# One fused hybrid network: a different order at the state-space join, and attention's first round written into the tail of the first top-1 stage

**Profile.** One profiled execution on the slowest core, in us unless ns is written; L12 is line 12 of the kernel. 1 busy time (PEld: TensorE's weight loads), 2 busy tenths in 40 slices (PEclk: granted clock), 3 DMA queues, 4 the chain that ended last, 5 costly groups with the idle time before them and its releaser, 6 DMA issues. The chain is left out here.

```text
span 2188.8 us, 28413 instructions
## 1 busy us (share of the span) xinstructions
PE 1633.5 (75%) x8355; PEld 968.6 (44%) x8402; DVE 1663.4 (76%) x3350; ACT 1059.2 (48%) x2010; POOL 1094.1 (50%) x875
## 2 busy tenths in 40 slices
PE   5636955899999996965556963897898898884692
PEld 2226941233333334963346941343444344343691
DVE  6985555888888864557885655999999989998564
ACT  4442650566666674637733641444444444431361
POOL 5635751222222013762227745666666666575776
PEclk8755976899999997987867986898898898896896
DMA  8703225333333301231013620000000000000363
GB/s 253 116 1 55 78 74 61 38 43 43 42 43 45 46 2 35 82 99 38 0 42 97 172 57 22 0 1 1 1 1 0 0 0 0 0 0 16 113 170 100
DMA packets 150618, 108.69 MB, mean 50 GB/s; under 512 B 16744, under 2 KB 141936, under 8 KB 150352
## 3 DMA queue, kind: packets, MB, share of 16 engines
q1 hardware_dynamic: 137296, 80.00, 18.5%
q0 software_dynamic: 13184, 27.06, 4.1%
HBM read 42.97 MB, written 44.38 MB: 40 GB/s over the span
## 5 line engine op out<-in xcount | busy, mean ns | idle before, releaser
L1831 POOL TENSOR_TENSOR m_hc<-m_state,bc 128x512 f32<-128x512 f32 x256 | 377.8, 1476 | 218.1 <-DVE m_state L1765 218.1
L1194 DVE TENSOR_REDUCE maxima<-banks 128x1 f32<-128x512 f32 x512 | 320.4, 681 | 48.0 <-remote 24.1
L1688 ACT ACTIVATE banks<-banks,rates 128x512 f32<-128x512 f32 x256 | 168.8, 661 | 338.3 <-PE banks L1526 337.7
L1150 ACT ACTIVATE h_p<-banks 128x512 f32<-128x512 f32 x512 | 274.7, 596 | 114.0 <-PE banks L1044 112.0
L1765 DVE TENSOR_TENSOR_SCAN m_state<-banks,m_drive 128x512 f32<-128x512 f32 x256 | 310.2, 1212 | 23.3 <-ACT banks L1688 20.9
L432 ACT ACTIVATE hid<-banks,slot 128x128 f32<-128x128 f32 x708 | 211.4, 367 | 142.2 <-PE banks L351 142.2
L351 PE MATMUL banks<-xt,slot 128*128 128x128 f32 x1416 | 218.2, 291 | 23.8 <-issue 19.9
L1036 PE MATMUL banks<-ks,qs 128*128 128x512 bf16 x470 | 190.4, 408 | 41.9 <-DMA qs<-nothing 23.1
L1517 PE MATMUL banks<-high,choose 128*128 128x512 f32 x256 | 148.0, 578 | 83.5 <-POOLq L52 43.0
L359 PE MATMUL banks<-slot,hid 128*128 128x128 f32 x1416 | 206.8, 282 | 0.0
L351 PEld LDWEIGHTS banks<-xt,slot 128*128 128x128 f32 x1416 | 191.1, 203 | 31.5 <-issue 27.7
(11 more groups left out here) (630 smaller groups left out, 3204.7 us busy)
## 6 DMA issues: line engine op xcount, KB each, us to landing
xg<-sorted_x SPq DMA_DIRECT2D x38, 256.0 KB
sorted_y<-ys SPq DMA_DIRECT2D x38, 256.0 KB
qs<-part SPq DMA_DIRECT2D x144, 64.0 KB
ks<-part SPq DMA_DIRECT2D x144, 64.0 KB
sorted_x<-zeros SPq DMA_DIRECT2D x3, 1984.0 KB, 15.6
xg<-rows SPq DMA_DIRECT2D x20, 258.0 KB
t1w<-in_t1w SPq DMA_DIRECT2D x16, 256.0 KB, 5.8
yg<-home SPq DMA_DIRECT2D x16, 256.0 KB
```

Source lines behind the costliest of these rows:

```text
L1150: act.activation(f.p[:, slot % 2, j, :], m.bank[5 + item % SHIFTED_BANKS][:, :], ACT.Exp, scale=1.0 / math.sqrt(HD)).then_inc(f.exps, 1)
L1194: dve.reduce_max(f.maxima[:, tile, head:head + 1], m.bank[bank][:, :], AX_X).then_inc(f.ring_read, 1)
L1688: act.activation(m.bank[2 + n % 2][:, :], m.bank[2 + n % 2][:, :], ACT.Exp, scale=f.rates[:, col:col + 1]).then_inc(f.decays, 1)
L1831: pool.tensor_tensor(f.hc[:, n % 8, :], f.state[:, n % 4, :], f.bc[:, now[1] % 2, 1, :], ALU.mult).then_inc(f.weighed, 1)
```

**Starting point.**

| what | value |
|---|---|
| median of 3 runs | 2196.28 us (2196.02 to 3198.2) |
| the profiled execution | 2190.83 us, of which the span of the core 2188.8 us |
| mean granted TensorE clock | 0.843 |
| busy over the span | PE 1633.5 (75%), DVE 1663.4 (76%), ACT 1059.2 (48%), POOL 1094.1 (50%) |

**Reference program.**

```python
x = x + rwkv(layernorm(x))          # a recurrence over the tokens
x = x + top1(layernorm(x))          # 8 experts, each token uses one, hidden size 512
x = x + attention(layernorm(x))     # 16 heads of 8 features, softmax over 512 keys
x = x + top1(layernorm(x))
x = x + laplace(layernorm(x))       # causal attention, one head
x = x + top2(layernorm(x))          # 8 experts, each token uses two, hidden size 256
x = x + mamba(layernorm(x))         # state-space layer: 256 channels x 16 states, scan over the tokens
x = x + top2(layernorm(x))
```

**Change tried.** Two joins are edited; no operation on data is added or left out but for a zero that is read from another tile.

At the state-space join the adds of batches 5 to 7 move to turn 30, behind the whole preparation of batch 0. POOL enters the state-space part between the gathers of batch 4 and batch 5 instead of batch 2 and batch 3, and normalises batch 1 behind the parting of the step sizes (n = 31).

At the first top-1 stage the five functions of attention become generators. Their first round is issued at the end of the top-1 stage, before the barrier, and the rest after it. POOL normalises batch 0 before the third last send. On ACT the fill follows the first round, on DVE the first round precedes the adds of the second part. SP waits for the fill only before the pieces that reach over row 63, which are the last three DMAs of the first half and the like ones of the second. The buffers are allocated in another order, so that `part`, `rest` and `nothing` no longer lie where `yg` and `ys` lie.

```diff
-LATE_ADDS = (4, 6, 13, 14, 15, 20)
+LATE_ADDS = (4, 6, 13, 30, 30, 30)
...
 def sorted_scalar(act, nc, m, s, f, stage):
-    if f.fill:
+    if f.heads:
         act.wait_ge(f.kept, f.base.kept + len(f.groups))
-        act.wait_ge(f.noted, f.base.noted + len(f.chunks) * f.back)
+        act.wait_ge(f.noted, f.base.noted + len(f.chunks))
...
-        heads_fill(act, m, f.fill)
...
 def sorted_vector(dve, nc, m, s, f, stage, last_stage):
     else:
+        if f.heads:
+            f.heads.vector = heads_vector(dve, nc, m, s, f.heads, stage + 1)
+            dve.wait_ge(f.added, f.base.added + len(f.parts[0].batches))
+            next(f.heads.vector)
         for part in f.parts[f.back:]:
             add_part(part)
...
 def sorted_pool(pool, nc, m, s, f, stage):
-            if f.state_space and p == 1 and b == part.batches[1]:
+            if f.state_space and p == 2 and b == part.batches[0]:
                 next(f.state_space.pool)
...
         for g in range(len(f.groups)):
+            if f.heads and g == len(f.groups) - 3:
+                normalise(pool, nc, m, s, (0, 0), stage + 1)
             send_back(g)
+        if f.heads:
+            f.heads.pool = heads_pool(pool, nc, m, s, f.heads, stage + 1)
+            next(f.heads.pool)
...
 def heads_tensor(pe, nc, m, s, f, stage):
-    rounds_unrolled(body)
+    body((0, 0), None, None)
+    yield
+    rounds_unrolled(body, done=1)
 def heads_scalar(act, nc, m, s, f, stage):
-    rounds_unrolled(body)
+    body((0, 0), None, None)
+    heads_fill(act, m, f)
+    yield
+    rounds_unrolled(body, done=1)
 def heads_vector(dve, nc, m, s, f, stage):
     ahead_steps = Steps(dve, f.ahead_steps, 3)
+    body((0, 0), None, None)
+    yield
     dve.memset(f.v[:, :, :, :, :], 0.0).then_inc(f.cleared, 1)
...
 def heads_pool(pool, nc, m, s, f, stage):
     pool.wait_ge(s.normed, BATCHES * stage + 3)
-    pool.memset(f.nothing[:, :], 0.0)
-    pool.memset(f.zero[:, :], 0.0).then_inc(f.stack_cleared, 1)
-    pool.wait_ge(f.stack_cleared, 3)
-    rounds_unrolled(body)
+    pool.memset(f.nothing[:, :], 0.0).then_inc(f.stack_cleared, 1)
+    body((0, 0), None, None)
+    yield
+    rounds_unrolled(body, done=1)
 def heads_sync(sp, nc, m, s, f, stage):
                     if parts[n] == part:
+                        if b[1] == 0 and (pair + 1) * HD > HALF_ROWS:
+                            sp.wait_ge(f.stack_cleared, 3)
                         sp.dma_start(stacked[pair * HD:(pair + 1) * HD, h, heads, :],
...
-    sp.wait_ge(f.stack_cleared, 3)
-    rounds_unrolled(body)
+    body((0, 0), None, None)
+    yield
+    rounds_unrolled(body, done=1)
...
 def mamba_pool(pool, nc, m, s, f, stage):
-            if ahead and ahead[1] and n == 20:
+            if ahead and ahead[1] and n == (20 if now else 31):
                 normalise(pool, nc, m, s, ahead, stage)
...
 # build: each engine's program calls next() on its generator at the end of the stage before attention
+                if n + 1 < len(stages) and stages[n + 1] == HEADS:
+                    heads.tensor = heads_tensor(pe, nc, m, s, heads, n + 1)
+                    next(heads.tensor)
                 between(pe, n)
...
+                elif n + 1 < len(stages) and stages[n + 1] == HEADS:
+                    pool.wait_ge(heads.parted, 1)
+                    credit(pool, s.stage, 1)
+                    pool.wait_ge(s.stage, 4 * (n + 1))
```

More of the change, by code:

```diff
@@ L129, in rounds, with rounds_unrolled @@
         straight(r)
-def rounds_unrolled(body, roles=3):
-    for r in range(BATCHES + roles - 1):
+def rounds_unrolled(body, roles=3, done=0):
+    for r in range(done, BATCHES + roles - 1):
         body(*[(0, r - n) if 0 <= r - n < BATCHES else None for n in range(roles)])
@@ L1250, in less @@
         pool.wait_ge(f.less_rests, count(b, 2, half + 1))
-        pool.tensor_tensor(f.less[:, 1, :], f.less_rest[:, :], f.zero[0:HALF_HEADS, :].to_broadcast([HALF_HEADS, S]), ALU.add).then_inc(f.less_middles, 1)
+        pool.tensor_tensor(f.less[:, 1, :], f.less_rest[:, :], m.zeros[0:HALF_HEADS, 0:1].to_broadcast([HALF_HEADS, S]), ALU.add).then_inc(f.less_middles, 1)
         pool.wait_ge(f.less_middles, count(b, 2, half + 1))
@@ L1264, in body @@
             pool.wait_ge(f.ring_read, value + SCORE_BANKS)
-            pool.tensor_tensor(f.part[:, :, 1, :], f.rest[:, :, :], f.zero[:, :].unsqueeze(2).to_broadcast([P, 2, S]), ALU.add).then_inc(f.middles, 1)
+            pool.tensor_tensor(f.part[:, :, 1, :], f.rest[:, :, :], m.zeros[:, 0:1].unsqueeze(2).to_broadcast([P, 2, S]), ALU.add).then_inc(f.middles, 1)
             pool.wait_ge(f.middles, count(new, 1, 1))
@@ L2010, in heads_buffers @@
     BF16 = mybir.dt.bfloat16
+    f.p, f.v = tmp("h_p", [P, 2, 4, S]), tmp("h_v", [P, 2, TILES, NHEADS, 32])
+    f.less, f.less_rest, f.o = tmp("h_less", [HALF_HEADS, 3, S], BF16), tmp("less_rest", [HALF_HEADS, S]), tmp("h_o", [P, S])
+    f.maxima, f.inverse, f.mean = tmp("maxima", [P, TILES, NHEADS]), tmp("h_inverse", [P, TILES, 4]), tmp("h_mean", [P, TILES, 4, HD])
     f.part, f.rest = tmp("part", [P, 2, 3, S], BF16), tmp("rest", [P, 2, S])
[L2012 to L2015, removed]
     f.nothing = tmp("nothing", [4, S], BF16)
-    f.v = tmp("h_v", [P, 2, TILES, NHEADS, 32])
     f.qs_words, f.ks_words = (tmp(n, [P, NHEADS * S])[:, :] for n in ("qs", "ks"))
@@ L2173, in experts_plan @@
             f.xs, f.yd = m.rows[f.turn] if f.back else m.xs, m.yd
-            f.fill = heads if HEADS in stages and stages.index(HEADS) == n + 1 else None
+            f.heads = heads if HEADS in stages and stages.index(HEADS) == n + 1 else None
             lanes = BATCHES * TILES * top
@@ L2309, in _ @@
                     sorted_sync(sp, nc, m, s, plans[n][0])
+                if n + 1 < len(stages) and stages[n + 1] == HEADS:
+                    heads.sync = heads_sync(sp, nc, m, s, heads, n + 1)
+                    next(heads.sync)
                 if kind == HEADS:
-                    heads_sync(sp, nc, m, s, heads, n)
+                    next(heads.sync, None)
             last = plans[-1][0]
@@ L2329, in _ @@
                         do(pe)
-                if stages[n] == MAMBA:
+                if stages[n] == HEADS:
+                    next(heads.tensor, None)
+                elif stages[n] == MAMBA:
                     next(mamba.tensor, None)
@@ L2348, in _ @@
                 arrived(act, stages[n], n)
-                if stages[n] == MAMBA:
+                if stages[n] == HEADS:
+                    next(heads.scalar, None)
+                elif stages[n] == MAMBA:
                     next(mamba.scalar, None)
@@ L2355, in _ @@
                     next(mamba.scalar)
+                if n + 1 < len(stages) and stages[n + 1] == HEADS:
+                    heads.scalar = heads_scalar(act, nc, m, s, heads, n + 1)
+                    next(heads.scalar)
                 between(act, n)
@@ L2373, in _ @@
                     vector(dve, nc, m, s, f, n, n + 1 == len(stages))
+                elif stages[n] == HEADS:
+                    next(heads.vector, None)
                 elif stages[n] == MAMBA:
@@ L2393, in _ @@
                 arrived(pool, stages[n], n)
-                if stages[n] == MAMBA:
+                if stages[n] == HEADS:
+                    next(heads.pool, None)
+                elif stages[n] == MAMBA:
                     next(mamba.pool, None)
@@ L2397, in _ @@
                     run(pool, nc, m, s, f, n)
-                if n + 1 < len(stages) and stages[n + 1] not in (TOP1, TOP2, MAMBA):
+                if n + 1 < len(stages) and stages[n + 1] not in (TOP1, TOP2, MAMBA, HEADS):
                     normalise(pool, nc, m, s, (0, 0), n + 1)
```

**Predicted.** No engine is busy throughout; PE stands still at two joins, before attention and before the state-space scan. Join 17.7 plus tail 11.6 make 29.3 us, so 2196.28 becomes 2167.0 us, range 2157 to 2181.

**After the run.** New time over old: 0.9833, so faster.

The changed kernel takes **2159.47 us** (median of 4 runs, 2154.19 to 2160.43) beside 2196.15 us for the kernel before on the same chip (median of 4, one of which, at 3198.2 us, is a slow run that the ratio leaves out). The ratio is **0.9833, 95% interval 0.9811 to 0.9855**: 1.7% less. The profiled execution took 2159.51 us (span 2157.5), 31.3 us less than that of before; the medians differ by 36.7.

A forecast was written before the change was run, and what follows sets the result against it.

The forecast's parts named there:

- POOL's wait at the join: Before the state-space scan, POOL's wait before L173 shrinks from 22.6 to about 2 us; moved gathers slow nothing.
- The join's sum: State-space join: preparation starts at the logarithm's end, 24 adds come last in 8.64 us, PE starts 17.7 us earlier.
- The port lock: State-space join: by the skill's full blocking the adds take 10.2 us, gain 16.0; the row's half cost was taken.
- The start of the stacking: Top-1 tail: SP starts stacking at 311.7 instead of 323.31, 11.6 us earlier; POOL's last send ends at 306.2.
- The landing: Top-1 tail: the 19 stacking DMAs keep their 22.4 us, so the first score comes at 334.1, 11.6 us earlier.
- Its two bounds, 8.5 and 18.4: Tail's gain in us: 8.5 if remaining fetches must land before the stacking does, 18.4 if landing took no time.
- The covers: Top-1 tail: ACT's fill ends at 322.3, costing next to nothing; clearing v ends at 327.3, 6.8 before the score.
- The sum: Both joins together: 17.7 + 11.6 = 29.3 us, between 24.5 and 37.7, giving 2167.0 us.
- The landing is quicker in the tail: Rival, top-1 tail: landing shortens until clearing v binds, 36.1 us gained in all, 2160.2 us; chance 0.12.
- The fill did not hold the stacking: Rival, top-1 tail: ACT's fill holds the stacking, 3 us are left there, 2175.6 us; chance 0.17.
- POOL used its idle time: Rival, state-space join: gathers do not use POOL's idle time, join gives 12, in all 23.5, 2172.8 us; chance 0.04.
- low clock: Rival, attention: 100 us at the low clock, 0.54 us lost for each us, make 2221 us; chance 0.04.

The follow-up runs named there:

- e1: The kernel before with only the three edits at the state-space join, without the tail's edits: 2173.72 us, ratio 0.9908 to the kernel before.
- e6: The changed kernel with POOL's new places but the late adds back at their old turns: 2156.31 us, ratio 0.9834 to the kernel before.
- e7: The changed kernel with only batch 7's add at turn 30, batches 5 and 6 at their old turns: 2151.16 us, ratio 0.9817 to the kernel before.
- e3: The changed kernel, but SP waits for all fetches to land before it stacks: landing 21.4 us, total 2159.03 us in a single execution.
- e8: e3 with one more 256 KB fetch issued behind SP's wait and not waited for: landing 17.65 us, total 2166.31 us in a single execution.
- e4: The changed kernel, but ACT's fill stands before the first round as in the kernel before: landing 21.4 us, first score at 343.17; no total given.
- e5: The changed kernel with the late adds at turn 30 but POOL's order as in the kernel before: 2171.65 us in one execution.

**Why the prediction was right, and where it was not.**

- **POOL's wait at the join.** Right: 1.73 us, about 2 forecast. The moved gathers were counted at nothing beside the expert groups; e1, which moves them and nothing ahead of them, has the join's first add 2.7 us earlier than the kernel before, not later.
- **The join's sum.** Right: 17.76 us measured, 17.7 forecast. L1754 starts with the logarithm, the low part ends the chain, and 24 adds follow. They took 8.19 us, forecast 8.64. What it left unsaid is that the two edits pull against each other: it priced the way that the change takes, and e6 and e7 show that the adds of batches 5 and 6 needn't have left their place.
- **The port lock, weighed against the row.** The sum by the rule that the forecast cites from the Trainium skill (10.2 us) was too long for the 24 adds, and the row nearly right on the size (8.64 for 8.19), but the rule holds for single wide instructions (below).
- **The start of the stacking.** Right: 311.55, forecast 311.7. POOL's last send ended at 306.03, forecast 306.2.
- **The landing.** This is the term that was mis-sized. The step read "The landing binds, and with it the bytes keep their length: 311.7 + 22.4 = 334.1". The landing did bind, but took 16.8 us: the tail gave 17.34 us, not 11.6. The forecast took the length from the same 19 DMAs in the trace, but there no transfer was in flight ahead of them, and e3 and e8 show that this is what the length hangs on. Its two bounds, 8.5 and 18.4, hold the value.
- **The covers.** Right: the fill ended at 320.26 (forecast 322.3) and cost nothing; the clearing of v ended at 325.0 (forecast 327.3), before the score.
- **The sum.** The joins gave 17.34 + 17.76 = 35.1 us against 29.3, all of the difference from the landing. Some 4 us of it were lost outside the two places, in the profiled pair.
- **The rivals.** "The landing is quicker in the tail" is what happened, though less than in full: v's clearing did not yet bind. Its time, 2160.2, is 0.7 from the median, in part by the spread of runs. Its chance of 0.12 leaned on "SP issued faster than they landed, so they were queued", which is true of a rate that itself can change. The fill did not hold the stacking, and POOL used its idle time. Attention did not run at the low clock: the granted clock was 1.00 from 400 to 800, and its end kept the lead of its first score.

**What to carry to other kernels.**

When a stage is moved, what transfers took in the old place is a fact of the old place: look at what is in flight ahead of them in both, and let the range reach down to the time that the queue needs to issue them. When two edits work on one join, price each alone; here the order of POOL's queue opened the hole, and work moved out of that hole only lengthened the end. And read a join by its first and last milestone: the length of a wait can stay the same while everything around it moves.

**What the runs showed of the hardware.**

**Small DMAs to few rows ran at 60 or at 100 GB/s.** Each stacking DMA writes 64 KB to 8 rows of SBUF. With none in flight before them they land at 59 to 68 GB/s (the kernel before from 326 to 344, e3 from 317 to 335, in windows of 3 us; e4 63 to 75). Behind a fetch to all 128 rows it is 73 GB/s in the first window of the changed kernel and 96 to 106 after it (e8: 80 to 98 from 321 to 333), near SP's rate of issue: 18 issues from 311.55 to 323.56 are 0.67 us each, and 64 KB in 0.67 us are 98 GB/s. Shown is that the transfer in flight decides it, and that the DMA engines run in step without it and out of step with it. Why being in step costs time is argued only. A reading that fits: in step the engines all write the 8 rows of one piece at the same time, and out of step they write several pieces at once. The Trainium skill, SBUF — State Buffer, section Door 1: The DMA port swizzle, says that a transfer's bandwidth goes by the number of ports that its rows reach, some 27.2 GB/s each; 8 rows reach two, an estimate of 54 GB/s for one piece and 109 for two at once. The two rates measured are near these, but no run here shows the ports.

**An add stands still for one POOL instruction at a time.** The 24 adds of the changed kernel, and the 8 of e5, as the views of their line give them (duration min/median/max in ns), and between them POOL's normalising beside the 24:

```profile
L632 DVE SCALAR_TENSOR_TENSOR x<-yg,front2gate,x x24: 337/347/1122, 1309.6 to 1317.4; 128x128 f32<-128x128 f32 x24
```

```profile
1308.54 2.04 POOL L173 TENSOR_TENSOR rstd<-mean_var,minus_half 128x4 f32<-128x4 f32 x1
1310.56 1.04 POOL L177 TENSOR_TENSOR xn<-x,mean_var 128x512 f32<-128x512 f32 x1
1311.74 1.16 POOL L181 TENSOR_TENSOR xn<-xn,rstd 128x512 f32<-128x512 f32 x1
```

```profile
L632 DVE SCALAR_TENSOR_TENSOR x<-yg,front2gate,x x8: 339/350/2422, 1322.4 to 1327.6; 128x128 f32<-128x128 f32 x8
```

Taken one by one in the trace of the change, two adds are long, 1012 ns beside L177 and 1122 beside L181. Four ran beside L173 in 339 or 340 ns, one in the gap between L177 and L181 in 337, and the other 17 after POOL was done, in 339 to 352. In e5 one add took 2422 ns beside L1844 (2.38 us at 1324.23). That agrees with the Trainium skill, SBUF — State Buffer, section SBUF: two separate sides: the loser is blocked for the whole instruction. L173, whose operands have 4 columns instead of 512 or 1024, blocked none, and there the measurement decides. DVE's low part in the chain itself (L1773) took 2.22 us beside POOL's low part L1844, and 1.25 us in e5, where POOL only issued gathers at that time. The cost is what the blocked adds lose, 8.19 - 3 x 2.32 = 1.23 us here, and the adds run on between two POOL instructions. The sum over POOL's instructions (3.27 us in the forecast) is a bound, not the price; only in e5, with wide POOL instructions back to back, did the loss (3.3 us) come near the 4.3 us that they shared (1322.35 to 1326.61).
